# New per-step orders on VectorE, ScalarE, GpSimd and the DMA queue in a fused attention and mixture-of-experts layer

### Which function is being tuned?

```python
def attention(x, cond):                       # x, cond: [B, 128, 1024]; 8 heads of 16 channels
    q, k, v = Wq @ x + bq, Wk @ cond + bk, Wv @ cond + bv
    k, v = pad(k, 8, 7), pad(v, 8, 7)         # a window of 16 keys round each position
    dots = einsum('bhdt,bhdtw->bhtw', qh, k_win) * 16 ** -0.5
    out = einsum('bhtw,bhdtw->bhdt', softmax(dots), v_win)
    return Wo @ out + bo

def ffn(x):                                   # rows of 1024, 8 experts of rank 64
    weights, sel = top_k(softmax(x @ gate_w.T), 2)
    weights = weights / sum(weights)
    return sum(w_full[:, e:e + 1] * (x @ lora_A[e].T @ lora_B[e].T) for e in range(8))

x = x + attention(layernorm(x), ctx)
x = x + ffn(layernorm(x))
```

### What does the change do?

The instruction orders inside `step` are rewritten on four engines. TensorE keeps its order, but waits for the first half of the transposed rows alone before the first four blocks of the down projection. VectorE runs `choose_experts` and scores 2 ahead of the first LayerNorm, cuts the gating in two with scores 2 between, transposes chunks 0, 1 and 2 one or two operations after their normalisation was asked for, and moves chunk 3's transpose and chunk 0's sum into the next step. LayerNorm's shift leaves VectorE: GpSimd multiplies the negated mean by the reciprocal deviation. The exponential of the gating gap takes both logits on ScalarE, so the subtraction is gone; a product and a sum there take other forms of instruction. ScalarE writes the mask of a chunk apart from its exponential, evacuates K ahead of the first LayerNorm's output, and makes `xn2` at the start of the next step. The residual load is issued after `place_v` and the load of `x`.

```diff
@@ sync, step
-                if prev:
-                    ... (wait stored, weights_lo)
-                    sp.dma_start(resid[prev.parity], x[prev_row]).then_inc(resid_in[prev.parity], 16)
                 if cur:
                     ...
                     place_v(cur)
                 if later:
                     ...
                     sp.dma_start(raw[:], x[later_row]).then_inc(x_in, 16)
+                if prev:
+                    ...
+                    sp.dma_start(resid[prev.parity], x[prev_row]).then_inc(resid_in[prev.parity], 16)
+                if later and later.c >= 1:
+                    sp.wait_ge(xn_lo, later.count(1, 1))
+                    sp.dma_start(raw[:], ctx[later_row]).then_inc(ctx_in, 16)
@@ tensor, step
                 if old:
-                    pe.wait_ge(xt_hi, old.count(2, 2))
-                    pe.wait_ge(xt_lo, old.count(2, 2))
+                    pe.wait_ge(xt_hi, old.count(2, 1))
+                    pe.wait_ge(xt_lo, old.count(2, 1))
...
                 if old:
+                    pe.wait_ge(xt_hi, old.count(2, 2))
+                    pe.wait_ge(xt_lo, old.count(2, 2))
                     for f in range(4, FK):
@@ scalar, the new step in full (later.c, cur.c == 0 or 1 cases left out)
+                if old:
+                    normalise_x1(old)
+                if prev:
+                    write_mask(prev, 3)
+                if cur:
+                    exponentials(cur, 0)
+                    evacuate_v(cur)
+                    write_mask(cur, 0)
+                if ahead:
+                    context_hi(ahead)
+                if old:
+                    rows_hi(old, 0)
+                    rows_hi(old, 1)
+                if prev:
+                    even_heads(prev, 2)
+                if ahead:
+                    place_q(ahead)
+                if cur:
+                    exponentials(cur, 1)
+                    write_mask(cur, 1)
+                if prev:
+                    even_heads(prev, 3)
+                if old:
+                    gap_exponential(old)
+                if prev:
+                    attention_hi(prev)
+                if cur:
+                    exponentials(cur, 2)
+                if ahead and cur:
+                    evacuate_k(ahead)
+                if old:
+                    inner_hi(old)
+                if later:
+                    normalise_x(later)
+                if cur:
+                    write_mask(cur, 2)
+                    exponentials(cur, 3)
+                    even_heads(cur, 0)
+                    even_heads(cur, 1)
+            def gap_exponential(old):
+                act.wait_ge(gate_step, old.count(GATE, 6))
+                nc.scalar.activation(gate[:, 1:2], top[:, 0:1], ACT.Exp, bias=top[:, 1:2],
+                                     scale=-1.0).then_inc(gap_exp, 1)
@@ vector, gating
-                nc.vector.tensor_tensor(gate[:, 0:1], top[:, 1:2], top[:, 0:1],
-                                        ALU.subtract).then_inc(gate_step, 1)
...
-                nc.vector.tensor_tensor(gate[:, 4:5], gate[:, 1:2], gate[:, 3:4], ALU.mult).then_inc(gate_step, 1)
+                nc.vector.tensor_scalar(gate[:, 4:5], gate[:, 1:2], gate[:, 3:4], None,
+                                        ALU.mult).then_inc(gate_step, 1)
...
-                nc.vector.tensor_tensor(pick[:, 2, :], pick[:, 0, :], pick[:, 1, :],
-                                        ALU.add).then_inc(gate_step, 1)
+                nc.vector.tensor_reduce(pick[:, 2, :], pick[:, 0:2, :].rearrange("p n e -> p e n"),
+                                        AX_X, ALU.add).then_inc(gate_step, 1)
@@ vector, layernorm_stats (the shift's scalar_tensor_tensor is gone)
+                nc.vector.tensor_scalar(var_eps[:, which, 1:2], moments[:, which, 0:1], -1.0, None,
+                                        ALU.mult).then_inc(semaphore, 1)
@@ vector, the new step in full (the steps without cur left out)
+                if prev:
+                    weights_transpose(prev, 3)
+                if cur:
+                    v_transpose(cur)
+                    weights_sum(cur, 0)
+                if old:
+                    rows_lo(old, 0)
+                    rows_lo(old, 1)
+                if prev:
+                    join_heads(prev, 1)
+                if cur:
+                    scores_shift(cur, 1)
+                    weights_transpose(cur, 0)
+                    weights_sum(cur, 1)
+                if prev:
+                    join_heads(prev, 2)
+                    join_heads(prev, 3)
+                if old:
+                    choose_experts(old)
+                if cur:
+                    scores_shift(cur, 2)
+                if old:
+                    gate_experts(old)
+                if later:
+                    first_norm(later)
+                if cur:
+                    weights_transpose(cur, 1)
+                if old:
+                    weigh_experts(old, 0)
+                    weigh_experts(old, 1)
+                if cur:
+                    weights_sum(cur, 2)
+                    scores_shift(cur, 3)
+                if old:
+                    inner_lo(old)
+                if prev and cur:
+                    residual(prev)
+                if cur:
+                    weights_transpose(cur, 2)
+                if prev and cur:
+                    second_norm(prev)
+                if cur:
+                    weights_sum(cur, 3)
+                if old:
+                    add_mixture(old, 0)
+                if ahead:
+                    scores_shift(ahead, 0)
+                if cur:
+                    join_heads(cur, 0)
+                if old:
+                    add_mixture(old, 1)
@@ gpsimd, the new step and what it calls
+            def rows_norm(which, step_done, ready, b):
+                pool.wait_ge(step_done, b.count(6, 6))
+                nc.gpsimd.tensor_tensor(rstd[:, which:which + 1], var_eps[:, which, 0:1], consts[:, 2:3],
+                                        ALU.pow).then_inc(ready[0], 1)
+                pool.wait_ge(ready[0], b.count(1, 1))
+                nc.gpsimd.tensor_tensor(shift[:, which:which + 1], var_eps[:, which, 1:2],
+                                        rstd[:, which:which + 1], ALU.mult).then_inc(ready[1], 1)
+                if prev:
+                    weights_norm(prev, 3)
+                if ahead:
+                    context_lo(ahead)
+                if cur:
+                    weights_norm(cur, 0)
+                    weights_norm(cur, 1)
+                if prev:
+                    attention_lo(prev)
+                if later:
+                    rows_norm(0, ln1_step, (rstd1, shift1), later)
+                if cur:
+                    weights_norm(cur, 2)
+                if later:
+                    normal_lo(later)
+                if prev:
+                    rows_norm(1, ln2_step, (rstd2, shift2), prev)
```

More of the change, by code:

```diff
@@ L67 @@
 D1 = ER2 + EXPERTS
+GATE = 12
 EPS = 1e-5
@@ L576, in evacuate_k, with evacuate_v, rows_hi @@
                                      bias=bias[:, 1:2]).then_inc(k_out, 1)
+            def evacuate_v(cur):
+                act.wait_ge(v_done, cur.count(1, 1))
+                if cur.c >= 1:
+                    act.wait_ge(v_t_done, cur.count(1, 0))
+                nc.scalar.activation(v_sb[:, PAD_LEFT:PAD_LEFT + T], bank_c[:], ACT.Identity,
+                                     bias=bias[:, 2:3]).then_inc(v_out, 1)
+            def rows_hi(old, n):
+                act.wait_ge(xt_done, old.count(2, n + 1))
+                half = slice(n * HALF, (n + 1) * HALF)
+                nc.scalar.activation(mid_split[:, 0, half], bank_a[:, half], ACT.Copy).then_inc(xt_hi, 1)
@@ new lines, in context_hi, with attention_hi @@
+            def context_hi(b):
+                act.wait_ge(ctx_in, b.count(16, 16))
+                nc.scalar.activation(ctx_split[:, 0, :], ctx_of(b), ACT.Copy).then_inc(ctx_hi, 1)
+            def attention_hi(prev):
+                act.wait_ge(attn_done, prev.count(CHUNKS, CHUNKS))
+                if prev.c >= 1:
+                    act.wait_ge(o_done, prev.count(2, 0))
+                nc.scalar.activation(attn_split[:, 0, :], attn[:], ACT.Copy).then_inc(attn_hi, 1)
+            def gap_exponential(old):
+                act.wait_ge(gate_step, old.count(GATE, 6))
+                nc.scalar.activation(gate[:, 1:2], top[:, 0:1], ACT.Exp, bias=top[:, 1:2],
+                                     scale=-1.0).then_inc(gap_exp, 1)
@@ new lines, in normalise_x, with normalise_x1 @@
+            def normalise_x(later):
+                act.wait_ge(shift1, later.count(1, 1))
+                for target in (x_split[:, 0, :], raw[:]):
+                    last = nc.scalar.activation(target, raw[:], ACT.Identity, bias=shift[:, 0:1],
+                                                scale=rstd[:, 0:1])
+                last.then_inc(xn_done, 1)
+            def normalise_x1(old):
```

(95 more changed lines are left out.)

135 lines of the change are left out of this document (33 added, 102 removed).

### Where does the old version spend its time?

How to read it: one execution, slowest core, us unless ns; L and a number is a source line. 1 busy time by engine, 2 the same in 40 slices (tenths; PEclk the granted TensorE clock), 3 DMA queues, 4 the chain that set the end, 5 groups by cost and what they waited for, 6 DMA issues and landing times.

```text
span 1261.8 us, 55007 instructions
## 1 busy us (share of the span) xinstructions
PE 1074.9 (85%) x24452; PEld 909.8 (72%) x24452; DVE 898.5 (71%) x1922; ACT 574.4 (46%) x809; POOL 416.9 (33%) x306
## 2 busy tenths in 40 slices
PE   4658898988989888998988989888988888989986
PEld 2547786776778677776776878677876777877875
DVE  3567777776768767777776778777677776778873
ACT  4545535444545444444444444444454444455431
POOL 3563323333323233233333223233233333323220
PEclk8778998889989889988989989989988989989999
DMA  4422233123232123232123232123231232332210
GB/s 169 121 70 53 70 87 80 47 67 87 70 86 72 51 70 86 71 86 66 57 70 87 70 87 66 59 67 87 71 86 42 64 86 71 87 86 69 55 36 34
DMA packets 157313, 92.87 MB, mean 74 GB/s; under 512 B 139680, under 2 KB 139808, under 8 KB 156704
## 3 DMA queue, kind: packets, MB, share of 16 engines
q1 hardware_dynamic: 157088, 89.25, 25.4%
HBM read 55.16 MB, written 16.78 MB: 57 GB/s over the span
## 4 chain that ended last, share of the span: by engine, by line
issue 43%; POOL 20%; PE 16%; DVE 13%; ACT 4%; DMA 2%; SPq 1%; POOLq 0%; DVEq 0%
PE bank_a L310 8%; POOL prob L911 8%; POOL ctx_split L917 5%; PE bank_c L310 3%; POOL x_split L943 3%; PE bank_b L360 3%; POOL attn_split L934 2%; DVE row_max L744 2%; DVE row_sum L758 1%; PE bank_b L339 1%; DMA raw<-x 1%; ACT k_sb L575 1%; DVE prob L750 1%; SPq L246 1%; DVE stats L673 1%
## 5 line engine op out<-in xcount | busy, mean ns | idle before, releaser
L911 POOL TENSOR_TENSOR prob<-prob,row_inv 128x512 f32<-128x512 f32 x128 | 134.4, 1050 | 427.8 <-DVE row_inv L762 426.1
L360 PEld LDWEIGHTS bank_b<-prob_t,v_diag 64*64 64x64 f32 x4608 | 214.3, 148 | 49.2 <-issue 26.2
L360 PE MATMUL bank_b<-prob_t,v_diag 64*64 64x96 f32 (+2 forms) x4608 | 228.8, 257 | 15.4 <-DMA v_diag<-v_t 14.4
L310 PE MATMUL bank_a<-down_split,mid_split 128*128 128x264 f32 (+1 forms) x1536 | 215.9, 289 | 8.5 <-issue 6.8
L310 PEld LDWEIGHTS bank_a<-down_split,mid_split 128*128 128x128 f32 x1536 | 194.8, 189 | 16.5 <-issue 8.6
L769 DVE STREAM_TRANSPOSE prob_t<-prob 128x768 f32<-128x768 f32 x128 | 124.9, 976 | 111.8 <-POOL prob L911 110.6
L310 PE MATMUL bank_a<-up_split,ht_split 128*128 128x512 f32 x768 | 194.3, 402 | 3.5 <-DVE ht_split L859 3.5
L558 ACT ACTIVATE prob<-prob 128x512 f32<-128x512 f32 x128 | 80.8, 631 | 248.5 <-DVE prob L750 248.3
L339 PEld LDWEIGHTS bank_b<-k_sb,q_diag 32*32 32x32 f32 x16384 | 153.4, 104 | 39.5 <-issue 33.3
L339 PE MATMUL bank_b<-k_sb,q_diag 32*32 32x32 f32 x16384 | 169.1, 194 | 9.3 <-issue 6.5
L310 PEld LDWEIGHTS bank_a<-up_split,ht_split 128*128 128x128 f32 x768 | 141.0, 190 | 34.1 <-ACT ht_split L634 3.4
(11 more groups left out here) (76 smaller groups left out, 1360.6 us busy)
## 6 DMA issues: line engine op xcount, KB each, us to landing
v_diag<-v_t SPq DMA_DIRECT2D x128, 132.0 KB
raw<-x SPq DMA_DIRECT2D x32, 512.0 KB, 4.1
resid_pair<-x SPq DMA_DIRECT2D x32, 512.0 KB, 4.4
out<-resid_pair SPq DMA_DIRECT2D x32, 512.0 KB, 2.6
raw<-ctx SPq DMA_DIRECT2D x31, 512.0 KB, 3.6
prob_t<-up_w SPq DMA_DIRECT2D x1, 1024.0 KB, 6.3
resid_pair<-up_w SPq DMA_DIRECT2D x1, 1024.0 KB, 5.7
v_diag<-down_w SPq DMA_DIRECT2D x1, 1024.0 KB, 7.6
```

Source lines behind the costliest of these rows:

```text
L310: return nc.tensor.matmul(dst, st[:, s, st_cols], mv[:, m, mv_cols], start=start and n == 0, stop=stop and n == 2)
L360: last = nc.tensor.matmul(bank_b[2 + m % 2][rows, lo * PW:hi * PW], value_blocks(b)[rows, n, :], prob_t[rows, at:at + (hi - lo) * KT], sta ...
L911: nc.gpsimd.tensor_tensor(weights_of(m), weights_of(m), row_inv[:, cols].unsqueeze(2).broadcast_to([P, CT, KT]), ALU.mult).then_inc(prob_d ...
```

### How long did it take before?

| | before |
|---|---|
| median of 3 runs (range) | 1264.25 us (1264.19 to 1271.45) |
| the profiled execution: its time, and the span of its trace | 1263.59 us, 1261.8 us |
| busy: TensorE matmul, weight load | 1074.9 us (85%), 909.8 us (72%) |
| busy: VectorE, ScalarE, GpSimd | 898.5 us (71%), 574.4 us (46%), 416.9 us (33%) |
| granted TensorE clock, mean | 0.916 |

### Did it help?

The edit saved 11.3% of the run time.

The changed kernel takes 1124.72 us (median of 4 runs, 1116.67 to 1132.28), against 1266.51 us for the kernel before (4 runs, one more than in the table above, 1264.19 to 1271.45): a ratio of 0.8875, with a 95% interval of 0.8805 to 0.8945. That is 142 us less, where 134 were forecast. The profiled execution took 1123.15 us.

A forecast was written before the change was run, and what follows sets the result against it. TensorE was taken to bound the steady steps: a floor near 31 us plus 1.2 us of new waits gives 32.2 us, 4.5 us less over about 30 steps, so 1264 less 135, about 1130 us, range 1098 to 1195 us.

The forecast's parts named there:

- its two waits: TensorE in a steady step: 2.2 us for the gated hidden rows and 1.1 us for the evacuated K, both expected to end.
- The lower clock behind the waits: TensorE after its idle time: granted clock 0.55 for 2.7 us, costing 1.8 us a step, most of which returns.
- the 3 us won on VectorE: VectorE before the hidden rows: gating goes first and the shift leaves, winning some 3 us, enough for the whole 2.2 us wait.
- The shift's 2.35 us: VectorE's 128x1 LayerNorm shift ahead of the gating takes 2.35 us while GpSimd is busy; the change takes it off VectorE.
- one step of 36.76 us: The steady step the forecast started from: TensorE's matmuls busy for 32.65 us, VectorE with 27.92 us of work.
- The 1.2 us of new waits a step: Allowance added to the floor because VectorE's work stays in order and is denser, giving a step of 32.2 us.
- its floor: Shortest steady step on TensorE: 32.65 us of matmuls less 1.8 us for the clock, near 31 us.
- the 4.1 us of idle time: TensorE's idle time in the 36.76 us step, said to come mainly from the waits for hidden rows and K.
- The strongest way to the other side: VectorE waits for GpSimd's chunk 0 normalisation, adding 5 us of TensorE waits a step: about 1290 us; slower by over 1%, 0.04.

### Why was the prediction right?

The forecast was 1130 us, with a range of 1098 to 1195 us; the kernel takes 1124.72 us, a ratio of 0.8875 (0.8805 to 0.8945) to the kernel before.

The main cause of the gain is the order of work in one stretch of each step, between TensorE's first half of the down projection and its output projection. There TensorE waited for two things in every step: for the gated hidden rows from VectorE (53.8 us over 24 steps) and for K from ScalarE (28.0 us over 25). The new orders in this stretch are these: VectorE does the gating and chunk 2's subtraction ahead of the first LayerNorm, ScalarE evacuates K ahead of that LayerNorm's output, and GpSimd normalises chunk 2 and computes the low half of the attention output earlier. With these alone, put into the kernel before, the time was 1138.81 us, a ratio of 0.8982 (0.891 to 0.9054): 90% of the gain (0.1018 of 0.1125). The other chunks' new places, the order of the loads, TensorE's earlier start on half of the rows, the gating's two shorter steps and the shift on GpSimd share the rest; no run parts them, and the two ratios' intervals overlap.

Point by point:

- **TensorE bounds the step, and its two waits are what there is to win: right in the main.** After the change neither wait is in the trace between 200 and 1000 us. There TensorE's idle time fell from 98 to 39 us, and the two waits had made 70 us of the 98. Before, TensorE was the busiest engine, but it bounded the step only in part: work of other engines, and time for which the profile shows no cause, made most of the chain. TensorE's matmuls are busy for 30.59 us in a step of 31.04 us, and the chain that ended last is TensorE's for 86% of the span, against 16% before.
- **The lower clock behind the waits comes back: right.** In the middle of the run, from 200 to 1000 us, the granted clock rose from 0.92 to 0.99 (the two levels are 1.2 and 2.4 GHz, and a mean between them is a share of each). The prediction put the price at 1.8 us of a step; the matmuls of a step took 32.65 us before and take 30.59 us after, which is 2.1 us less. The output projection shows it best, first before and then after:

```profile
615.04 2.69 PE L310 MATMUL bank_c<-attn_split,w_split 128*128 128x512 f32 x6 [1.29 <-ACT k_sb L575]
...
609.83 1.63 PE L312 MATMUL bank_c<-attn_split,w_split 128*128 128x512 f32 x6
```

  The six matmuls took 2.69 us, in a stretch at a clock of 0.55 behind idle times of 1.65 and 1.29 us, and take 1.63 us now. The Trainium skill, in "TensorE: Matmul & The Clock Gate", Part 1, says that the clock gate passes either half of the pulses or all of them, by how busy the array has been; the trace agrees, as this stretch follows TensorE's idle time.
- **VectorE's order makes the wait for the hidden rows, ScalarE's that for K, and the new orders end both: right, but either order alone is worth next to nothing.** With the gating alone ahead of the first LayerNorm the kernel took 1262.42 us (ratio 0.9968, 0.9938 to 0.9999): the wait for the hidden rows fell from 2.2 to 1.1 us a step, and that for K rose from 1.1 to 2.2 us. With ScalarE's order alone it took 1263.17 us (0.9995). With ScalarE's old order alone put back into the changed kernel it took 1258.93 us (0.9931). The two waits lie one behind the other on TensorE's path, and their sum from 200 to 1000 us barely moved in these three: 70.2 us before, 68.9, 68.3 and 67.4 us. Each engine's order only helps when the other's is there. The prediction counted both, so its sum stood; had it credited each with its own wait, either half would have been forecast wrong by tens of us (2.2 us times 30 steps is 66 us).
- **What the 3 us won on VectorE consist of: half right.** The prediction gave them to the gating's new place and to the shift's leaving together. The place hardly counts once the rest is changed: with the first LayerNorm's statistics put back ahead of the gating in the changed kernel, the time was 1134.06 us (0.8965, 0.8901 to 0.9028), an interval that overlaps that of the changed kernel. The wait for x, from 200 to 1000 us, was then 10.0 us, against 35.2 us in the kernel before. The greater part fits the shift's 2.35 us: with the gating alone moved ahead in the kernel before, the shift still took 2.35 us between it and the products for the hidden rows, and TensorE still waited 1.1 us a step for them. Nor was it needed to take the mask write away from in front of K: in the 1138.81 us kernel it still stands there, and K waits 1.51 us for TensorE.
- **The shift's 2.35 us and GpSimd: right that it went away, and right that GpSimd's work beside it was the reason.** The shift was slow since GpSimd's low half of the attention output ran beside it. It averaged 1145 ns before, over the first LayerNorm's shifts, which met the low half, and the second's, which did not (158 to 2356 ns); on VectorE again, in the changed kernel where the two don't meet, 143 ns, and the kernel took 1156.36 us (0.9124), with VectorE waiting 0.7 us for the reciprocal deviation, a power that GpSimd computes, and TensorE 0.8 us for the hidden rows in each step. With the new orders of VectorE and ScalarE in the stretch, but GpSimd's low half still behind the power, the kernel took 1207.95 us (0.9516); with that one GpSimd instruction moved ahead, 1138.81 us (0.8982). With the same instruction moved back in the changed kernel, where GpSimd computes the shift, the time is 1120.22 us (0.8809), as good as the changed kernel. So the GpSimd order and the moved shift are two cures for one collision, and either takes it off the path that TensorE waits for. With the low half ahead, it still meets VectorE elsewhere: in the 1138.81 us kernel in some steps a `CAST` that takes 2.23 us beside it, in the changed kernel two instructions of the gating. TensorE has next to no wait behind either. The GpSimd move alone in the kernel before was not tried, so what it brings without the other two orders is open. The Trainium skill, in "GPSIMD Engine Reference", section 8, says that GpSimd shares its SBUF interfaces with VectorE and contends with VectorE's instructions that have two SBUF inputs or run in a two-port mode; the shift reads two SBUF operands, and the trace agrees.
- **The size of a step: two small errors that cancel in part.** The prediction took one step of 36.76 us as typical. It was a short one, without the wait that comes in every second step, and its clock of 0.95 was above the 0.92 of the middle of the run: from the logits of the first batch (114.9 us) to those of the 29th (1168.2 us) a step took 37.6 us. After, between the same marks (114.4 and 1024.0 us), it takes 32.5 us, against 32.2 forecast. The 28 steps give 28 times 5.1, or 144 us, and the last stretch, from there to the end, is 4 us longer than before (97.3 against 93.6 us), which leaves the 140 us between the two traces.
- **The 1.2 us of new waits a step: the kind was wrong, and the size fits by luck.** It was left for VectorE's dense order, and no such wait came. The prediction set its floor as if all the 4.1 us of idle time went, though 0.8 us of it belonged to neither wait. What is left now is time in which TensorE waits for nothing that the profile shows ("issue"), and most of that was there before: from 200 to 1000 us 27.3 us, or 1.3 us a step, and after the change 38.4 us, or 1.6 us a step. The allowance of 1.2 us stood in its place. Most of it is one wait in front of the V projection in every second step, 1.6 us long before and 2.7 us now, so that steps of 31.04 and 33.32 us follow each other. The loop's body is two steps long, which fits a cost of the loop's turn; a longer body was not tried, so that reading is open, and so is why the wait grew.
- **The strongest way to the other side did not occur:** TensorE has no wait for the low half of the rows in the middle of the run.

### What carries over to other kernels?

When one engine bounds a step and waits twice in it, find the chain behind each wait and change both orders together: here VectorE's gating or ScalarE's order alone gave under 0.5%, both gave 5%, and both with one more instruction moved on a third engine gave 10%. Before an engine's instruction is called slow, look at what ran on its neighbour beside it, and then either separate the two in time, or move one, or let them meet where the bounding engine does not wait. Take the length of a step from a mark in the first and the last of them, and not from one that happens to be on the screen.

### What was not expected of the hardware?

- The collision with GpSimd also takes `TENSOR_SCALAR`. The two `pick` instructions (128x8, one tensor and two per-partition scalars, all in SBUF) took 0.48 us together in the kernel before and 1.61 us in the step of the changed one that is shown, where GpSimd's 2.36 us low half ran beside them; with that low half moved away they took 0.48 us again. So does a 128x2 `CAST`: it took 2.23 us beside the low half and 0.17 us elsewhere. A gating product in the new scalar form ran in 0.21 us in the same stretch.
- An idle time of TensorE can be paid again behind it: in the kernel with ScalarE's old order six matmuls took 2.90 us after a wait of 3.25 us, and 1.63 us where there was none. But not every idle time is: in the changed kernel the six matmuls of a V projection took 1.64 us behind a wait of 2.57 us, and 2.92 us behind one of 2.51 us.
